# Gate logits on the vector engine instead of TensorE, and three PSUM banks instead of two for TensorE's small jobs

## The chip, the cores and the metric

One core of a Trainium2 chip runs the whole kernel. The metric is device time in microseconds. TensorE is called PE here, the vector engine DVE, the scalar engine ACT, GpSimd POOL and the queue of SyncE SP.

## The reference, cut to what matters

One transformer layer on 32 sequences of 64 tokens, 288 channels, 16 heads of 18, all in fp32. The condition vector gives six modulation vectors for each sequence. After attention comes a mixture of 4 experts, of which each token uses 2:

```
mod = silu(c) @ w_adaln + b_adaln            # shift, scale, gate, twice
h = ln(x) * (1 + sc_msa) + sh_msa
o = attention(h @ w_qkv + b_qkv) @ w_proj + b_proj
x = x + g_msa * o
xn = ln(x) * (1 + sc_mlp) + sh_mlp           # rows of 288
gate_logits = xn @ w_gate                    # 288 x 4
top 2 of 4, softmax over the two
moe = sum over the two of weight * (gelu(xn @ w1[e] + b1[e]) @ w2[e] + b2[e])
out = x + g_mlp * moe
```

What the change touches is `gate_logits`: for each of 2048 tokens four dot products of length 288.

## The kernel before, in words

The 2048 tokens are 16 tiles of 128 rows (two sequences each). All instructions of an engine stand in one written order; semaphores tie the engines together. There are three stages.

**Prologue.** The modulation is computed on PE (L1189), copied out by DVE (`modulation`, L849 and L852), written to DRAM and spread from there over the rows. POOL and DVE normalise the first four tiles (`norm1`).

**Attention, periods 0 to 15.** In period t PE computes the scores of tile t (`scores`, L1325), its weighted values (`weigh_values`, L1338), the maxima of tile t+1 (`max_scores` L1302, `move_max` L1312) and a list of jobs. A job writes one PSUM bank and another engine reads it out. The kinds are T1 (transposes of a normalised tile, L1196 and L1197), QK (14 matmuls at L1171 for two tiles, four of them for each two tiles), V (7 matmuls, L1171), OT (transposes of the attention output, L1196), PJ (output projection, 7 matmuls, L1171) and T2 (transposes of the second normalised tile, L1248). The jobs alternate between banks 2 and 3, and `job` lets PE wait until the job two before it has been read (`wait_read`). The T1 job counts as read at h1_ready, the OT job at ox_ready: both are set by DVE, by the last instruction of `lo_of_x` and `lo_of_o` (L891, L893). A T2 job is read out by ACT into `yT` (`evict_y`), and one period later `choose_logits` (L1275) multiplies `yT` with the four gate columns, six matmuls as the profile counts them, into columns of bank 0. DVE copies the four logits out (`keep_logits`, L960). In odd periods `select` (L971 to L981) then ranks the experts of two tiles, PE counts places (`count_places`, L1286 to L1290), and DVE turns them into row numbers (`route`, L988 to L1006).

DVE's order in an odd period t is: keep_logits(t-2), select, residual(t-1) (L937 to L943), normalise(t) (L927 to L931), neg_max(t+1) (L911), lo_of_x(t+3), add_max(t+1) (L919), norm2(t-1) (L951, L953), route, lo_of_o(t), lo_of_x(t+4). Even periods have keep_logits, neg_max, residual, normalise, add_max, norm2, lo_of_o.

PE's order in an odd period is: scores(t), choose_logits(t-2), QK, PJ(t-1), weigh_values(t), max_scores(t+1), T1, V, move_max(t+1), OT(t), count_places, T1, V, T2(t-1). In an even one: scores(t), choose_logits(t-2), QK, max_scores(t+1), PJ(t-1), QK, weigh_values(t), move_max(t+1), QK, OT(t), T2(t-1).

POOL makes normalised tiles ahead (L577 to L580), the inverse spread of norm2 (`inverse_spread`, L586 and L587) and, once the routes of two tiles are known, writes their rows to DRAM with four indirect DMAs (`send_rows`, L598).

**Experts.** When all rows have been written and padded, 17 items of 256 rows go through two matmul layers (L1422, L1435), PE almost without a pause.

Buffers that the change touches: `max_t`, the transposed maxima, is bank 1; `pj` has two slots; `yT` has two slots; `kT` is free until the first QK job has been read.

Of the kernel before, what the change touches and what calls it, by code (L numbers as in the profile page):

```python
# [31 lines left out]
P = 128  # L32
# [5 lines left out]
def adaln_moe_kernel(nc, x, cond, w_ada, b_ada, w_qkv, b_qkv, w_proj, b_proj, w_gate, w1, b1, w2, b2, out):  # L38
# [48 lines left out]
    with ctx:  # L87
# [3 lines left out]
        def sem(name):  # L91
# [3 lines left out]
        max_t = ps[:, 1, :].bitcast(BF16)  # L95
# [82 lines left out]
        yT = sb("yT", [P, 2, KT, P], FP32, sa)  # L178
# [6 lines left out]
        pj = sb("pj", [P, 2, C], FP32, sa)  # L185
# [6 lines left out]
        kTb = sb("kTb", [P, HG, CT], BF16, sa)  # L192
        sa.close()
# [46 lines left out]
        var2_ready, rstd2_ready, y2_ready, t2_done, yT_ready = map(  # L240
            sem, ("var2_ready", "rstd2_ready", "y2_ready", "t2_done", "yT_ready"))
        lg_done, lg_ready, rmax_ready, rexp_ready, sel_ready, rt_done, rt_read, route_ready, items_ready = map(
            sem, ("lg_done", "lg_ready", "rmax_ready", "rexp_ready", "sel_ready", "rt_done", "rt_read",
                  "route_ready", "items_ready"))
# [53 lines left out]
        PV, LGC, RTC = 0, 320, 352  # L298
# [24 lines left out]
        LAST = [("PJ", NT - 1), ("T2", NT - 1)]  # L323
        JOBS = FIRST + [job for t in range(NT) for job in own_jobs(t)] + LAST
        BANK = {job: 2 + n % 2 for n, job in enumerate(JOBS)}
# [343 lines left out]
        def _(act):  # L669
# [49 lines left out]
            def evict_y(t):  # L719
                act.wait_ge(t2_done, upto(t + 1))  # L720
                if t >= 2:
                    act.wait_ge(lg_done, upto(t - 1))
                bank = BANK["T2", t]
                copy(yT[:, t % 2, 0:KF], ps[:, bank, 0:KF * P].rearrange("p (k t) -> p k t", t=P))
                copy(yT[0:CR, t % 2, KF], ps[0:CR, bank, KF * P:KT * P]).then_inc(yT_ready, 1)

# [21 lines left out]
            start_counts(act, h1_hi, qk_read, v_ready, ox_hi, yT_ready, exp_done, rexp_ready, gelu_done, xT_hi, w1hi, w2hi)  # L748
            evict = {"T1": evict_x, "QK": evict_qk, "V": evict_v, "OT": evict_o, "T2": evict_y}
# [16 lines left out]
            evict_y(NT - 1)  # L766
# [39 lines left out]
        def _(dve):  # L806
# [59 lines left out]
            dve.wait_ge(consts_ready, 8)  # L866
            V.memset(wqk[RB:KB, REST, NH:2 * NH, HD:VW].bitcast(FP32), 0.5)
# [65 lines left out]
            def residual(t):  # L933

                dve.wait_ge(ld_mods2[t // 2 % 2], 16 * SEQS * (t // 4 + 1))
                dve.wait_ge(pj_done, upto(t + 1))
                V.tensor_tensor(pj[:, t % 2, :], ps[:, BANK["PJ", t], 0:C], mods2[:, t % TPC, 0, :], ALU.mult  # L937
                                ).then_inc(pj_read, 1)
                dve.wait_ge(pj_read, upto(t + 1))
                V.tensor_tensor(x_sb[:, t, :], x_sb[:, t, :], pj[:, t % 2, :], ALU.add).then_inc(x2_ready, 1)  # L940
# [15 lines left out]
            def keep_logits(t):  # L956

                dve.wait_ge(lg_done, upto(t + 1))
                at = LGC + E * (t % TPC)
                V.tensor_copy(logits[:, t % TPC, :], ps[:, PV, at:at + E]).then_inc(lg_ready, 1)  # L960
# [66 lines left out]
            def period(t):  # L1027

                u, even = t // 2 + 1, t % 2 == 0
                chosen = [w for w in range(NP) if select_period(w) == t]  # L1030
                if t >= 2:
# [43 lines left out]
            keep_logits(NT - 2)  # L1075
            keep_logits(NT - 1)
# [87 lines left out]
        def _(pe):  # L1164
# [34 lines left out]
            def wait_read(kind, n):  # L1199

                pe.wait_ge({"T1": h1_ready, "QK": qk_read, "V": v_ready, "OT": ox_ready, "PJ": pj_read,
                            "T2": yT_ready}[kind], upto(n + 1))
# [40 lines left out]
            def transpose_y(t):  # L1243

                pe.wait_ge(y2_ready, upto(t + 1))
                bank, rows = BANK["T2", t], y2[:, t % TPC, 0:C]
                for k in range(KF):
                    nc.tensor.transpose(ps[:, bank, P * k:P * (k + 1)], rows[:, P * k:P * (k + 1)], ident[:])  # L1248
                nc.tensor.transpose(ps[0:CR, bank, KF * P:KT * P], rows[:, KF * P:C], ident[:]).then_inc(t2_done, 1)

            issued = list()
            work = {"T1": transpose_x, "QK": project_qk, "V": project_v, "OT": transpose_o, "PJ": project_o,
                    "T2": transpose_y}
# [9 lines left out]
            def choose_logits(t, at_period):  # L1263

                pe.wait_ge(yT_ready, upto(t + 1))
                pe.wait_ge(o_ready, upto(at_period))
                if t > 0:
                    pe.wait_ge(lg_ready, upto(t))
                routed = [w for w in range(NP - 1) if select_period(w) < at_period]
                if routed:  # L1270
                    pe.wait_ge(rt_read, upto(len(routed)))
                at = LGC + E * (t % TPC)
                for k in range(KT):
                    rows = slice(0, P if k < KF else CR)
                    last = M(ps[:, PV, at:at + E], yT[rows, t % 2, k, :], wg[rows, k, :],  # L1275
                             start=(k == 0), stop=(k == KF))
                last.then_inc(lg_done, 1)

            def count_places(w):

                pe.wait_ge(sel_ready, upto(w + 1))
                if w < NP - 1:
                    pe.wait_ge(o_ready, upto(select_period(w) + 1))
                    pe.wait_ge(lg_ready, upto(select_period(w) - 1))
# [44 lines left out]
            def weigh_values(t):  # L1329

                pe.wait_ge(v_ready, upto(t + 1))
                pe.wait_ge(exp_done, upto(t + 1))
                if t > 1:
                    pe.wait_ge(lg_ready, upto(t - 1))
                for h in range(NH):
                    for q in range(SEQS):
                        rows = slice(N * q, N * (q + 1))
                        last = M(ps[rows, PV, VW * h:VW * (h + 1)], pT[rows, h % 4, h // 4, :],  # L1338
                                 va[rows, t % TPC, h, :], start=True, stop=True)
                last.then_inc(pv_done, 1)  # L1340

            def period(t):
# [3 lines left out]
                if t >= 2:  # L1346
                    choose_logits(t - 2, t)
# [33 lines left out]
                if t > 0:  # L1381
                    job("T2", t - 1)

            start_counts(pe, t1_done, qk_done, v_done, mx_done, mt_done, st_done, pv_done, ot_done, pj_done,
                         t2_done, lg_done, rt_done, t_done, s1_done, s2_done)
# [10 lines left out]
            pe.wait_ge(ld_small, 2 * 16)  # L1396
# [3 lines left out]
            choose_logits(NT - 2, NT)  # L1400
            job("T2", NT - 1)
            choose_logits(NT - 1, NT)
# [65 lines left out]
```

## Time and profile before

| what | value |
|---|---|
| median of 3 runs | 601.51 us (601.39 to 601.63) |
| the profiled execution's own time | 603.67 us |
| its span, first to last instruction | 601.9 us |
| granted TensorE clock, mean | 0.886 of full speed |
| PE busy, DVE busy | 503.9 us, 315.6 us |
| attention, periods 0 to 15 | from 60.8 us to about 294 us of the span |
| experts | from about 346 us to the end |

The span is the time between the first and the last instruction of one profiled execution. The profiled execution took 2.16 us more than the median of the timed ones, and 1.77 us of it lie outside the span. Busy times are of one engine each and overlap with those of others.

### The profile page before, as it was taken

How to read it: one execution, taken by the hardware profiler on the slowest of the kernel's cores; microseconds unless marked ns; L12 is line 12 of the kernel's file. 1: busy time of each engine (PE TensorE's matmuls, PEld its weight loads, DVE VectorE, ACT ScalarE, POOL GpSimd, SP SyncE). 2: the span in 40 equal slices, each digit the busy share in tenths (PEclk: the TensorE clock that was granted, in tenths of full speed). 3: DMA queues.
4: the chain of work that ended last, by engine and by line, in shares of the span. 5: the costliest groups of instructions: out<-in, count | busy, mean ns of one | idle time of the engine just before them, and what ended most of it. 6: DMA issues, size and time to landing. Idle time of an engine off the chain costs nothing.

```text
span 601.9 us, 15652 instructions
## 1 busy us (share of the span) xinstructions
PE 503.9 (84%) x5700; PEld 467.0 (78%) x5700; DVE 315.6 (52%) x834; ACT 232.9 (39%) x479; POOL 194.4 (32%) x232
## 2 busy tenths in 40 slices
PE   0937979797979797988548699998999999999991
PEld 0127968686868686877548699997999999999990
DVE  5272365555464636456564555457476555555551
ACT  1004423333334233435017464374764444444440
POOL 6045022363526251221432323123224223323331
PEclk9967879897799879985559999999999999999996
DMA  9585102915152313236346715245522222223220
GB/s 282 183 195 126 25 3 61 296 65 140 39 139 87 102 50 81 96 88 239 112 171 227 274 44 196 82 145 184 158 85 84 83 83 83 81 83 85 83 70 6
DMA packets 36468, 71.01 MB, mean 118 GB/s; under 512 B 4203, under 2 KB 24813, under 8 KB 36410
## 3 DMA queue, kind: packets, MB, share of 16 engines
q1 hardware_dynamic: 28802, 47.94, 28.7%
q0 software_dynamic: 5872, 20.06, 9.2%
q10 hardware_dynamic: 1736, 2.23, 1.2%
q8 instruction: 37, 0.61, 0.4%
q14 instruction: 21, 0.17, 0.1%
HBM read 49.27 MB, written 21.68 MB: 118 GB/s over the span
## 4 chain that ended last, share of the span: by engine, by line
PE 70%; DVE 10%; DMA 8%; issue 4%; POOL 3%; SPq 2%; ACT 1%; POOLq 0%; ACTq 0%; DVEq 0%
PE ps L1435 19%; PE ps L1422 19%; PE ps L1171 16%; PE ps L1338 5%; PE ps L1325 3%; DMA rows_scratch<-y,places 2%; PE ps L1275 2%; DMA w_ada_sb<-in_L_cond_b_adaln_dram 2%; PE ps L1189 2%; POOL rows_scratch L598 1%; DVE mpad L911 1%; PE ps L1196 1%; DMA rows_scratch<-pad_rows 1%; DVE qT L919 1%; DMA xr<-rows_scratch 1%
## 5 line engine op out<-in xcount | busy, mean ns | idle before, releaser
L1422 PE MATMUL ps<-xT,w1s 128*128 128x256 f32 (+1 forms) x1071 | 131.8, 284 | 8.7 <-DVE xT L1107 4.4
L1422 PEld LDWEIGHTS ps<-xT,w1s 128*128 128x128 f32 (+1 forms) x1071 | 130.0, 194 | 9.8 <-issue 5.0
L1435 PE MATMUL ps<-w2s,hs 128*128 128x288 f32 x918 | 127.6, 299 | 0.0
L1435 PEld LDWEIGHTS ps<-w2s,hs 128*128 128x128 f32 x918 | 123.6, 190 | 0.6 <-DVE hs L1122 0.3
L654 POOL DMA_INDIRECT out_dram<-y_out,item_to x34 | 40.0, 1177 | 164.4 <-DVE y_out L1141 149.5
L1122 DVE TENSOR_TENSOR hs<-h,hs 128x512 fp32r<-128x512 f32 (+1 forms) x85 | 52.5, 637 | 56.2 <-ACT hs L785 56.1
L1171 PE MATMUL ps<-h,wqk 128*128 128x256 f32 (+1 forms) x448 | 70.2, 317 | 1.5 <-DVE h L893 1.5
L1171 PEld LDWEIGHTS ps<-h,wqk 128*128 128x128 f32 (+1 forms) x448 | 64.9, 221 | 2.3 <-issue 1.9
L784 ACT ACT_TABLE_LOAD x17 | 21.8, 1283 | 109.7 <-PE ps L1422 109.7
L784 ACT ACTIVATE h<-ps 128x512 f32<-128x512 f32 (+1 forms) x85 | 47.6, 559 | 15.2 <-PE ps L1422 8.2
L648 POOL DMA_INDIRECT acc<-out_dram,next_w x34 | 41.6, 1223 | 28.3 <-issue 28.3
L598 POOL DMA_INDIRECT rows_scratch<-y,places x32 | 35.6, 1112 | 46.2 <-issue 45.7
L785 ACT ACTIVATE hs<-ps 128x512 fp32r<-128x512 f32 (+1 forms) x85 | 47.7, 561 | 0.0
L586 POOL TENSOR_SCALAR rstd<-mv 128x1 f32<-128x1 f32 x16 | 3.7, 231 | 114.1 <-DVE mv L943 114.0
L1132 DVE TENSOR_TENSOR y_add<-ps,b_b 128x288 f32<-128x288 f32 x34 | 15.6, 458 | 47.1 <-PE ps L1435 47.0
L1171 PE MATMUL ps<-wv,h 128*128 128x288 f32 (+1 forms) x112 | 25.3, 382 | 16.8 <-DVE ox L893 15.3
L1338 PEld LDWEIGHTS ps<-va,pT 64*64 64x64 f32 x1024 | 34.2, 146 | 2.5 <-issue 1.6
L1338 PE MATMUL ps<-va,pT 64*64 64x19 f32 x1024 | 35.8, 216 | 0.0
L1171 PEld LDWEIGHTS ps<-wv,h 128*128 128x128 f32 (+1 forms) x112 | 21.0, 253 | 18.9 <-DVE ox L893 17.0
L911 DVE TENSOR_REDUCE mpad<-ps 128x16 bf16<-128x1024 f32 x16 | 19.6, 1228 | 26.3 <-PE ps L1302 26.3
L679 ACT ACTIVATE h<-ps 128x256 fp32r<-128x256 f32 (+1 forms) x32 | 8.7, 325 | 50.7 <-PE ps L1197 50.7
L577 POOL TENSOR_SCALAR y<-x_sb,mv,rstd 128x288 f32<-128x288 f32 x14 | 19.0, 1361 | 22.3 <-DMA mods<-mods_scratch 22.0
(176 smaller groups left out, 695.1 us busy)
## 6 DMA issues: line engine op xcount, KB each, us to landing
mods<-mods_scratch SPq DMA_DIRECT2D x16, 432.0 KB, 5.9
xr<-rows_scratch SPq DMA_DIRECT2D x18, 360.0 KB, 3.4
w_raw<-in_L_cond_w_dram SPq DMA_DIRECT2D x4, 1296.0 KB, 8.6
item_g<-rows_scratch SPq DMA_DIRECT2D x17, 288.0 KB, 4.2
mods<-mods_scratch SPq DMA_DIRECT2D x16, 288.0 KB, 6.9
w_raw<-in_L_cond_w_dram SPq DMA_DIRECT2D x4, 1152.0 KB
rows_scratch<-pad_rows SPq DMA_DIRECT2D x5, 648.0 KB, 7.6
x_sb<-in_x_dram SPq DMA_DIRECT2D x4, 576.0 KB, 15.4
```

The source lines that it names most:

```text
L577: link(nc.gpsimd.tensor_scalar(y, x_sb[:, t, :], mv[:, t, 0:1], rstd[:, t:t + 1], ALU.subtract, ALU.mult))
L598: nc.gpsimd.indirect_dma_start(rows_dram, bass.IndirectOffsetOnAxis(ap=places[:, choice, i, 0:1], axis=0), y2[:, i, :], None).then_inc(row ...
L648: nc.gpsimd.indirect_dma_start(acc[:, i, :], None, out_rows, bass.IndirectOffsetOnAxis(ap=next_w[:, i, E:E + 1].bitcast(I32), axis=0), bou ...
L654: nc.gpsimd.indirect_dma_start(out_rows, bass.IndirectOffsetOnAxis(ap=item_to[:, i:i + 1], axis=0), y_out[:, i, :], None, bounds_check=T - ...
L784: nc.scalar.activation(h32[:, p % 2, 0:w], pair_slot(p), ACT.Gelu_apprx_tanh)
L785: nc.scalar.activation(hs[:, 0, 2 * p:2 * p + w // IR, :], pair_slot(p).rearrange("p (j t) -> p j t", t=IR), ACT.Gelu_apprx_tanh).then_inc ...
L911: V.tensor_reduce(mpad[:].rearrange("p g (i w) -> p g i w", w=HW)[:, :, :, HD], ps[:, 4:8, HG * N:2 * HG * N].rearrange("p i (g k) -> p g ...
L1122: V.tensor_tensor(lo, h32[:, p % 2, 0:w], hi, ALU.subtract).then_inc(h_ready, 1)
L1171: last = M(out_ap, stat(rows, a), mov(rows, b), start=(n == 0), stop=(n == len(PAIRS) - 1))
L1338: last = M(ps[rows, PV, VW * h:VW * (h + 1)], pT[rows, h % 4, h // 4, :], va[rows, t % TPC, h, :], start=True, stop=True)
L1422: last = M(unit_slot(j), w1s[e % 2][rows, a, j, :], xT[rows, b, :], start=(k == 0), stop=(k == len(PAIRS) - 1))
L1435: last = M(ps[:, 4 + i, 0:C], hs[:, a, j, rows], w2s[e % 2][:, b, j, :], start=(j == 0 and k == 0), stop=(j == HJ - 1 and k == 2))
```

## The change

The four gate columns are spread over all 128 partitions once, in the prologue. DVE writes `gate_rep` (in `kT`): for each of the 288 channels and 4 experts the gate value repeated 128 times. PE transposes this with 12 transposes into banks 0 to 3, so that each partition holds all four gate columns as rows of 288, and ACT copies them to `gate_w`. PE waits for that copy before its first T1 job.

In the periods, T2, `evict_y`, `choose_logits` and `keep_logits` are gone. In their place DVE runs `gate(t-1)` right after `norm2(t-1)`: four `tensor_tensor_reduce` instructions, each multiplying the 288 values of a row with one gate column and summing them into one logit. Each is linked to the next by a semaphore wait.

PE's jobs turn over banks 1, 2 and 3, and a job waits for the third job before it instead of the second. `max_t` moves from bank 1 to the second half of bank 4. `pj` has one slot. `weigh_values` waits for the route's reading of bank 0 instead of for the logits.

```diff
-        max_t = ps[:, 1, :].bitcast(BF16)
+        max_t = ps[:, 4, 256:512].bitcast(BF16)
...
-        yT = sb("yT", [P, 2, KT, P], FP32, sa)
+        gate_w = sb("gate_w", [P, E, C], FP32, sa)
+        gated = sb("gated", [P, C], FP32, sa)
...
-            if t > 0:
-                jobs.append(("T2", t - 1))
...
-        BANK = {job: 2 + n % 2 for n, job in enumerate(JOBS)}
+        BANK = {job: 1 + n % 3 for n, job in enumerate(JOBS)}
...
+            act.wait_ge(gw_done, 1)
+            copy(gate_w[:], ps[:, 0:E, 0:C]).then_inc(gw_ready, 1)
...
+            dve.wait_ge(ld_small, 2 * 16)
+            V.tensor_copy(gate_rep[:, 0:KF], wg[:, 0:KF].unsqueeze(3).broadcast_to([P, KF, E, P]))
+            V.tensor_copy(gate_rep[0:CR, KF], wg[0:CR, KF].unsqueeze(2).broadcast_to([CR, E, P])).then_inc(gw_spread, 1)
...
+            def gate(t):
+
+                dve.wait_ge(gw_ready, 1)
+                dve.wait_ge(y2_ready, upto(t + 1))
+                for e in range(E):
+                    last = V.tensor_tensor_reduce(gated[:], y2[:, t % TPC, 0:C], gate_w[:, e, :], 1.0, 0.0,
+                                                  ALU.mult, ALU.add, logits[:, t % TPC, e:e + 1])
+                    if e < E - 1:
+                        link(last)
+                last.then_inc(lg_ready, 1)
...
-                if t >= 2:
-                    keep_logits(t - 2)
...
                 if t > 0:
                     norm2(t - 1)
+                    gate(t - 1)
...
-                if len(issued) > 2:
-                    wait_read(*issued[-3])
+                if len(issued) > 3:
+                    wait_read(*issued[-4])
...
+            pe.wait_ge(gw_spread, 1)
+            pe.wait_ge(sT_ready, 1)
+            for e in range(E):
+                for k in range(KF):
+                    nc.tensor.transpose(ps[:, e, P * k:P * (k + 1)], gate_rep[:, k, e, :], ident[:])
+                last = nc.tensor.transpose(ps[:, e, KF * P:C], gate_rep[0:CR, KF, e, :], ident[0:CR, 0:CR])
+            last.then_inc(gw_done, 1)
+            pe.wait_ge(gw_ready, 1)
```

## Rows read from the trace of the kernel before

**Rows 1.** The page: busy us (share) xinstructions; granted clock in 40 slices, tenths.
```profile
PE 503.9 (84%) x5700; PEld 467.0 (78%) x5700; DVE 315.6 (52%) x834; ACT 232.9 (39%) x479; POOL 194.4 (32%) x232
...
PEclk9967879897799879985559999999999999999996
```

**Rows 2.** Busy time by stretch (pairs of periods): busy and instructions per engine, granted clock, DMA.
```profile
87.10:117.20 30.10, 25.62 (x452) 23.28 (x451) 16.57 (x53) 10.39 (x25) 6.70 (x12) 0.90 0.53 147
...
180.60:209.55 28.95, 24.45 (x448) 22.15 (x447) 16.60 (x53) 10.39 (x25) 12.54 (x18) 0.91 0.30 88
...
209.55:241.90 32.35, 28.05 (x448) 25.54 (x448) 16.14 (x53) 10.39 (x25) 12.52 (x18) 0.82 0.28 80
```

**Rows 3.** Waits of PE, 60 to 295 us: total us, times, longest.
```profile
PE ps L1171 <- DVE ox L893: 17.1, 7, 2.7
```

**Rows 4.** Timeline, even period t=8 and start of t=9: start, us, engine, line, tile [idle].
```profile
182.75 1.92 PE L1171 MATMUL ps<-h,wqk 128*128 128x256 f32 x14
...
192.52 0.52 DVE L953 SCALAR_TENSOR_TENSOR y<-y,rstd,mods 128x288 f32<-128x288 f32 x1
...
193.18 0.41 PE L1248 MATMUL ps<-ident,y 128*128 128x128 f32 x2 [1.04 <-DVE y L953]
...
193.84 0.28 DVE L893 TENSOR_TENSOR ox<-ps,ox 32x128 fp32r<-32x128 f32 x1
...
194.62 0.92 PE L1275 MATMUL ps<-wg,yT 128*128 128x4 f32 x6
...
197.26 1.10 PE L1171 MATMUL ps<-wp,ox 128*128 128x288 f32 x7
```

**Rows 5.** Timeline, odd period t=9 and start of t=10.
```profile
200.38 0.26 DVE L927 RECIPROCAL rden<-ps 128x16 f32<-128x16 f32 x1 [0.25 <-PE ps L1338]
...
204.30 0.52 DVE L953 SCALAR_TENSOR_TENSOR y<-y,rstd,mods 128x288 f32<-128x288 f32 x1
...
206.94 2.05 PE L1171 MATMUL ps<-wv,h 128*128 128x288 f32 x7 [2.72 <-DVE ox L893]
...
207.35 0.28 DVE L893 TENSOR_TENSOR h<-ps,h 32x128 fp32r<-32x128 f32 x1
...
212.62 3.35 PE L1171 MATMUL ps<-h,wqk 128*128 128x256 f32 x14
```

**Rows 6.** Prices: lines L940, L953 (ns min/median/max), and single instructions of the timeline.
```profile
L940 DVE TENSOR_TENSOR x_sb<-x_sb,pj x16: 458/458/459, 77.9 to 296.6; 128x288 f32<-128x288 f32 x16
...
L953 DVE SCALAR_TENSOR_TENSOR y<-y,rstd,mods x16: 517/519/929, 82.9 to 301.6; 128x288 f32<-128x288 f32 x16
...
205.63 0.14 DVE L997 TENSOR_REDUCE r_ends<-r_masked 128x2 f32<-128x8 f32 x1
...
82.38 1.10 POOL L579 TENSOR_TENSOR y<-y,mods 128x288 f32<-128x288 f32 x1
...
182.01 1.03 ACT L736 ACTIVATE pT<-ps 128x1024 f32<-128x1024 f32 x1 [0.77 <-PE ps L1325]
```

**Rows 7.** Timeline of the prologue, 32 to 55 us.
```profile
32.34 0.07 DVE L867 MEMSET wqk<- 2x16 f32 x1
...
40.23 0.69 PE L1196 MATMUL ps<-ident,y 128*128 128x128 f32 x2 [2.78 <-POOL y L580]
...
41.74 0.42 DVE L891 TENSOR_TENSOR h<-ps,h 128x256 fp32r<-128x256 f32 x1 [2.06 <-ACT h L679]
...
53.19 0.44 PE L1196 MATMUL ps<-ident,y 128*128 128x128 f32 x2 [0.85 <-ACT qTb L704]
...
54.47 3.24 PE L1171 MATMUL ps<-wv,h 128*128 128x288 f32 x14 [0.73 <-DVE h L893]
```

**Rows 8.** Timeline of the last periods, and the chain of waits behind them.
```profile
280.16 0.28 DVE L893 TENSOR_TENSOR ox<-ps,ox 32x128 fp32r<-32x128 f32 x1
...
283.65 2.05 PE L1171 MATMUL ps<-wp,ox 128*128 128x288 f32 x7
...
298.24 11.00 DMA rows_scratch<-y,places
```

More of the change, by code:

```diff
@@ L184, in adaln_moe_kernel @@
         ox = sb("ox", [P, 2, 5, P], FP32R, sa)
-        pj = sb("pj", [P, 2, C], FP32, sa)
+        pj = sb("pj", [P, C], FP32, sa)
         assert 9 * C + KT * B <= TPC * 3 * C
@@ L192, in adaln_moe_kernel @@
         kTb = sb("kTb", [P, HG, CT], BF16, sa)
+        gate_rep = kT[:].rearrange("p g t -> p (g t)")[:, 0:KT * E * P].rearrange(
+            "p (k e q) -> p k e q", k=KT, e=E)
         sa.close()
@@ L239, in adaln_moe_kernel @@
             sem, ("ot_done", "ox_hi", "ox_ready", "pj_done", "pj_read", "x2_ready"))
[L240 to L244, printed above, removed]
+        var2_ready, rstd2_ready, y2_ready = map(sem, ("var2_ready", "rstd2_ready", "y2_ready"))
+        gw_spread, gw_done, gw_ready, lg_ready = map(sem, ("gw_spread", "gw_done", "gw_ready", "lg_ready"))
+        rmax_ready, rexp_ready, sel_ready, rt_done, rt_read, route_ready, items_ready = map(
+            sem, ("rmax_ready", "rexp_ready", "sel_ready", "rt_done", "rt_read", "route_ready", "items_ready"))
         w1hi, w1_ready, w2hi, w2_ready, t_done, xT_hi, xT_ready, next_kept = map(
@@ L296, in spare @@
             return ap[:, C:CX].rearrange("p (r n) -> p r n", n=CR)
-        PV, LGC, RTC = 0, 320, 352
+        PV, RTC = 0, 320
         def own_jobs(t):
@@ L717, in evict_o @@
                 hi_of_tile(ox[:, t % 2], BANK["OT", t]).then_inc(ox_hi, 1)
-            def evict_y(t):
-                act.wait_ge(t2_done, upto(t + 1))
-                if t >= 2:
[L722 to L725, printed above, removed]
             def weigh_choice(w):
@@ L746, in w2_hi @@
                 copy(w2s[e % 2][:, 0], w2_raw[:]).then_inc(w2hi, 1)
[L748 to L749 removed]
+            start_counts(act, h1_hi, qk_read, v_ready, ox_hi, exp_done,  rexp_ready, gelu_done, xT_hi, w1hi, w2hi)
+            evict = {"T1": evict_x, "QK": evict_qk, "V": evict_v, "OT": evict_o}
+            act.wait_ge(gw_done, 1)
+            copy(gate_w[:], ps[:, 0:E, 0:C]).then_inc(gw_ready, 1)
             for kind, n in FIRST:
@@ L936, in residual @@
                 dve.wait_ge(pj_done, upto(t + 1))
-                V.tensor_tensor(pj[:, t % 2, :], ps[:, BANK["PJ", t], 0:C], mods2[:, t % TPC, 0, :], ALU.mult
+                V.tensor_tensor(pj[:], ps[:, BANK["PJ", t], 0:C], mods2[:, t % TPC, 0, :], ALU.mult
                                 ).then_inc(pj_read, 1)
                 dve.wait_ge(pj_read, upto(t + 1))
-                V.tensor_tensor(x_sb[:, t, :], x_sb[:, t, :], pj[:, t % 2, :], ALU.add).then_inc(x2_ready, 1)
+                V.tensor_tensor(x_sb[:, t, :], x_sb[:, t, :], pj[:], ALU.add).then_inc(x2_ready, 1)
                 dve.wait_ge(x2_ready, upto(t + 1))
@@ L954, in norm2 @@
                                        ALU.mult, ALU.add).then_inc(y2_ready, 1)
[L956 to L960, printed above, removed]
+            def gate(t):
[7 more added lines that the diff above has]
+                last.then_inc(lg_ready, 1)
             def select(w):
@@ L1074, in _ @@
             norm2(NT - 1)
-            keep_logits(NT - 2)
-            keep_logits(NT - 1)
+            gate(NT - 1)
             select(NP - 1)
@@ L1199, in wait_read @@
             def wait_read(kind, n):
-                pe.wait_ge({"T1": h1_ready, "QK": qk_read, "V": v_ready, "OT": ox_ready, "PJ": pj_read,
-                            "T2": yT_ready}[kind], upto(n + 1))
+                pe.wait_ge({"T1": h1_ready, "QK": qk_read, "V": v_ready, "OT": ox_ready, "PJ": pj_read}[kind],
+                           upto(n + 1))
             def transpose_x(t):
@@ L1241, in project_o @@
                              lambda r, b: wp[r, b, :]).then_inc(pj_done, 1)
[L1243 to L1249, printed above, removed]
             issued = list()
-            work = {"T1": transpose_x, "QK": project_qk, "V": project_v, "OT": transpose_o, "PJ": project_o,
-                    "T2": transpose_y}
+            work = {"T1": transpose_x, "QK": project_qk, "V": project_v, "OT": transpose_o, "PJ": project_o}
             def job(kind, n):
@@ L1258, in job @@
                 issued.append((kind, n))
-                if len(issued) > 2:
-                    wait_read(*issued[-3])
+                if len(issued) > 3:
+                    wait_read(*issued[-4])
                 work[kind](n)
[L1263 to L1277, printed above, removed]
             def count_places(w):
                 pe.wait_ge(sel_ready, upto(w + 1))
-                if w < NP - 1:
-                    pe.wait_ge(o_ready, upto(select_period(w) + 1))
-                    pe.wait_ge(lg_ready, upto(select_period(w) - 1))
+                pe.wait_ge(o_ready, upto(min(select_period(w) + 1, NT)))
                 o = [ps[:, PV, RTC + E * k:RTC + E * (k + 1)] for k in range(3)]
@@ L1332, in weigh_values @@
                 pe.wait_ge(exp_done, upto(t + 1))
-                if t > 1:
-                    pe.wait_ge(lg_ready, upto(t - 1))
+                routed = len([w for w in range(NP) if select_period(w) < t])
+                if routed > 0:
+                    pe.wait_ge(rt_read, upto(routed))
                 for h in range(NH):
@@ L1380, in period @@
                     job("V", 2 * u + 1)
-                if t > 0:
-                    job("T2", t - 1)
             start_counts(pe, t1_done, qk_done, v_done, mx_done, mt_done, st_done, pv_done, ot_done, pj_done,
-                         t2_done, lg_done, rt_done, t_done, s1_done, s2_done)
+                         rt_done, t_done, s1_done, s2_done)
+            pe.wait_ge(gw_spread, 1)
[6 more added lines that the diff above has]
+            pe.wait_ge(gw_ready, 1)
             for kind, n in FIRST:
@@ L1399, in _ @@
             job("PJ", NT - 1)
-            choose_logits(NT - 2, NT)
-            job("T2", NT - 1)
-            choose_logits(NT - 1, NT)
             count_places(NP - 1)
```

7 lines of the change are left out of this document (1 added, 6 removed).

## The prediction

> **What bounds the kernel now.** I read the page first, then the stretches, PE's waits, and the timeline of one pair of periods. PE is busy 84% of the span; in the experts' stage (the last 22 slices or so) its granted clock is full and nothing of the change reaches it, so whatever is won has to be won before that. In the attention stage the clock changes between its levels from slice to slice, and DVE is busy only about half of the time [rows 1]. The pairs of periods from 87.1 to 241.9 us (five of them, the first, the shortest and the last stand in the rows) take 30.96 us on average, from 28.95 at a mean clock of 0.91 to 32.35 at 0.82: the spread is the clock's [rows 2]. The longest wait of PE there is the one for the last DVE instruction of `lo_of_o`, at a V job: 17.1 us in 7 waits, up to 2.7 us each [rows 3]. Six of them are V(t+2) jobs of odd periods, one the last PJ.
>
> The timeline shows what the two sides do. In the even period t=8 the first QK starts at 182.75, norm2 ends at 193.04, T2 follows after 1.04 us of idle, then scores, logits, QK, and PJ at 197.26. PJ needs `lo_of_o`, ended at 194.12, so here PE's own queue decides [rows 4]. In the odd period DVE starts normalise at 200.38, when the weighted values are done, and runs practically without a gap until the last `lo_of_x` ends at 207.63. PE waits 2.72 us for `lo_of_o`, because V's bank was OT's, and resumes at the low clock (2.05 us for 7 matmuls against 1.10 for the 7 of PJ) [rows 4, 5]. So an odd period is DVE-bound for its last 7.25 us, and the change puts work just there.
>
> **The price of `gate`.** The trace has no multiply-and-sum. Nearest is a DVE multiply or add of 128x288 from SBUF, 458 ns; with a per-partition scalar 517 ns, and 0.55 us from start to start when linked. The longest of L953 took 929 ns, beside POOL's two-source L579, which itself took 1.10 us. The smallest DVE instructions take 0.14 us [rows 6]. Bounds: 4 x 0.49 = 1.96 us (458 ns and 0.03 for the link), and 4 x 0.96 = 3.8 us. I take 0.57 each, the plain multiply plus somewhat less than one smallest instruction for writing the sum: 2.3 us a period. Below 458 ns I see no way, as the streams are the same.
>
> Two rules of the Trainium skill bear on this. That the multiply with a scalar took 517 ns and not about 760 [rows 6] speaks against this one: "Vector Engine (DVE) Microarchitecture Reference", section "Points that are easy to get wrong", says that the scalar-tensor-tensor layout with two SBUF sources that are not bf16 runs at half rate. By that rule the sum below would be a rival's, not mine. And "VectorE: DVE Perf Modes", section "Two Vector instructions with no wait between them", says that an operation that writes out its accumulator is two instructions; by that the price would be up to 0.63 us each, 2.5 instead of 2.3. No row here has an accumulator.
>
> **Even to odd.** T2 with its wait and the logits leave PE's queue: PE would be ready for PJ at about 197.26 - 1.5 - 0.9 = 194.9. DVE: norm2 ends 193.04, plus 2.3, plus the 0.72 of `lo_of_o` is 196.1, PJ at about 196.15. PJ moves 1.1 us forward, and DVE, not PE, is late there (idle of PE about 1.2 us) [rows 4]. If the price were 1.96, it would be 1.45. `select` no longer waits for logits; it fits between `lo_of_o` and residual, beside the 1.1 us of PJ, and residual has slack until the weighted values are done.
>
> **Odd to even.** Normalise starts 1.1 us earlier. DVE's chain of 7.25 grows by 2.3. The third bank lets V(t+2) go when the V before it has been read, long before; V and the scores of t+1 run in the shadow of the DVE chain, T2 and the logits are gone. What now stops PE is the first QK, which needs the last `lo_of_x` by its data and OT's bank. Before, QK started 4.1 us after that instruction in the short pair (28.95 + 182.75 = 211.70 against 207.63; in the pair of the rows 212.62); after, 0.1 us. So this crossing gives 4.0 - 2.3 = 1.7. PE is then idle for about 3.6 us (an estimate: the 2.7 of now, plus 2.3 of `gate` and 0.7 for the last `lo_of_x`, less about 1.1 for V and 1.0 for the scores), longer than the 2.7 now, after which the clock fell. So I let it fall again: the QK group then takes 3.35 us instead of 1.92, 1.4 us lost [rows 4, 5]. Before, V, T2 and scores ran at the low level; they were in the 4.1.
>
> A pair gains 1.1 + 1.7 - 1.4 = 1.4 us; with six pairs 8.4, and I take 8.0, as the pair of periods 0 and 1 has neither logits nor the first T2.
>
> **Prologue.** The spread copies stand ahead of the memsets at 32.34: 1536 columns at about 1.1 to 1.6 ns (L940 with and without its fixed part), 1.9 us. Then 12 transposes, at 0.3 us at the low clock 3.6 us; ACT copies 1152 columns, by the 1.03 us for 1024 about 1.15 us. Sum about 39.0; T1(0) takes 1.1 us more, T1(1) waits for POOL until 40.23 in any case. DVE has 2.06 us of idle before 41.74 to take in its own 1.9. So it is just hidden; I take 0.3 us (0 to 1.5). If POOL's work did not cover it, all of 3.5 us would show. In the first jobs PE waits 0.85 us at 53.19 for the reading of the job two before, and 0.73 at 54.47 behind it; with three banks V(0) can start at 53.2, and V runs less at the low clock (3.24 us for 14 matmuls, against 2 x 1.1): 1.2 to 2.1, I take 1.7. Net gain 1.4 [rows 7].
>
> **Last periods.** In 12 to 15 no T1 is left. Crossing 12 to 13 gives 1.1 as above; at 14 to 15 PJ(14) started 3.2 us after `lo_of_o` ended (280.44 to 283.65), so it gives 3.2 - 2.3 = 0.9, and 13 to 14, of the same make, as much. The chain of period 15 up to `route` gets 2.3 with nothing to set against it. Sum 0.6 gained. Behind it the landing of the scattered rows, 11.00 us, sets the last route's scatter, and so the padding, the rows of item 1 and the experts; `gate(15)` and the route of the last pair end in its shadow (`route` about 1 us earlier or later changes nothing) [rows 8]. The four scatters of POOL are issued while DVE runs the chain as now; norm2 of the even period follows POOL's inverse spread by 1.9 us at least, also when the scatters start 4 us later against the next QK.
>
> **Other edits at nothing.** One slot of `pj`: both instructions are DVE's, with a wait between them already (L937, L940). `max_t` in bank 4: it is written after the maxima were read, and read before the next scores. ACT loses two copies a period and was idle more than half of it [rows 2]. `weigh_values` waits for a route read a period before. If one of these bit, each microsecond would count 16 times.
>
> **Sum.** 1.4 + 8.0 + 0.6 = 10.0 us. From the profiled execution's 603.67: 593.7; it stands 2.16 above the median of 601.51, so the median comes to 591.5. The price of `gate` counts about 16 times (twice in six pairs, four times at the end): at 1.96 us 586, at 2.7 us 598. That is this case's own range, 586 to 598.
>
> **Rivals.**
> - The multiply-and-sum takes the place of the PE wait and more (slower side). It decides from about 2.9 us a period on (10.0 / 16 over 2.3). At twice the streaming time, 0.76 + 0.03 each, 3.15 us: 10.0 - 16 x 0.85 = -3.6, 605. At 3.8 us it would be 615. The place is the chain between norm2 and the next QK. For it: the 929 ns of L953; against: 15 other L953 at about 517, and POOL is idle during the odd chain [rows 6].
> - The clock: with 3.6 us of idle in each pair, and 1.2 more, each pair is like the one at 0.82: 3.4 us above the short pair instead of 2.0 on average, 6 x 1.4 = 8.4 lost, 600 [rows 2].
> - The clock doesn't fall at the QK, since less idle comes in one piece than I think: 8.4 more gained, 583.
> - The change hardly acts, because the chain behind the last scatter (11.00 us of landing) takes up or gives back a few microseconds: 601 [rows 8].
>
> **Chances.** Forecast 0.55, dear multiply-and-sum 0.17, low clock 0.12, clock kept 0.08, hardly acting 0.08. Faster by over 0.2% (1.2 us, about what a measurement of this kernel tells from no change) 0.77, within 0.06, slower 0.17. The range 584 to 603 leaves out some 0.2: the dear case beyond break-even, and most of the kept clock.
>
> **What would show it.** In the trace of after: four instructions of 0.5 to 0.6 us behind L953's successor and 64 in all; no PE wait for `lo_of_o` at a V job, but one of 3 to 4 us at the first QK of even periods, behind `lo_of_x`, and one of about 1.2 us at the PJ of odd ones; pairs of 27.5 to 31 us; the scores of period 0 about 1.4 us earlier. PE's and ACT's busy time fall, DVE's rises by about 35 us. Wrong would be: instructions above 0.7 us, pairs not shorter than before with the first QK at the low clock throughout, or an attention stage that ends 10 us earlier with a total that doesn't.

## The result, and the profile after

The kernel with the change takes 582.08 us (581.13 to 582.62, 4 runs), the one before 601.57 us (601.39 to 604.04, 4 runs) beside it: 0.9665 of before, with an interval of 0.9636 to 0.9694. It gains 19.5 us. Forecast were 10.0 us and 591.5, with 584 as the lower end: the direction was right, the size too small by half, and the time lies outside the range.

The page of the profiled execution (581.13 us, span 579.3), to set beside [rows 1]. Its last line is the chain of work that ended last, by engine:

```profile
PE 473.2 (82%) x5568; PEld 445.1 (77%) x5568; DVE 344.4 (59%) x948; ACT 225.3 (39%) x448; POOL 194.7 (34%) x232
...
PEclk9958979887979798955589799898999999999997
...
PE 61%; DVE 17%; issue 7%; DMA 6%; POOL 5%; SPq 2%; ACT 1%; DVEq 0%; POOLq 0%
```

On that chain PE had 70% and DVE 10% before. PE lost 30.7 us of busy time. The removed matmuls and transposes are a part of that; another is that the same matmuls run less at the low clock. DVE gained 28.8 us. The five pairs from scores(2) to scores(12), before (first fence, the whole stretch; three of its pairs are in [rows 2]) and after, with busy us and instructions of PE, PEld, DVE, ACT and POOL, then the granted clock:

```profile
87.10:241.90 154.80, 132.74 (x2236) 120.72 (x2236) 82.14 (x265) 51.94 (x125) 59.65 (x86) 0.85 0.37 105
```

```profile
79.19:103.97 24.78, 21.69 (x431) 20.03 (x430) 17.76 (x52) 9.32 (x21) 5.34 (x10) 0.93 0.35 92
103.97:134.86 30.89, 24.43 (x431) 22.75 (x430) 21.30 (x71) 9.38 (x21) 14.79 (x20) 0.83 0.61 174
134.86:161.33 26.47, 21.62 (x430) 19.98 (x429) 18.94 (x65) 9.33 (x21) 12.84 (x18) 0.94 0.43 120
161.33:189.17 27.84, 22.28 (x431) 20.64 (x430) 20.12 (x68) 9.32 (x21) 12.68 (x18) 0.88 0.32 92
189.17:217.00 27.83, 22.06 (x431) 20.42 (x430) 20.55 (x68) 9.33 (x21) 12.69 (x18) 0.88 0.32 92
79.19:217.00 137.81, 112.09 (x2147) 103.83 (x2146) 98.66 (x320) 46.69 (x105) 58.34 (x84) 0.89 0.41 116
```

The five pairs fell from 154.80 to 137.81 us: 17.0 us, 3.4 a pair, where 1.4 were forecast. One pair, the second, hardly fell: 30.89 us against 31.10. PE's waits from 55 to 275 us of after (total us, times, longest), to set beside [rows 3]:

```profile
PE ps L1170 <- DVE h L889: 21.9, 6, 4.2
PE ps L1170 <- DVE ox L889: 14.3, 9, 4.2
PE ps L1284 <- DVE mpad L907: 4.8, 6, 1.9
```

The wait for `lo_of_o` at V is gone; PE now waits for `lo_of_x` at the first QK of even periods, and for `lo_of_o` at PJ (6.0 us of the 14.3 in the five pairs, the rest in the last periods). The timeline of PE, period 7 to the start of 8:

```profile
153.89 1.17 PE L1170 MATMUL ps<-wp,ox 128*128 128x288 f32 x7 [1.05 <-DVE ox L889]
...
160.23 1.17 PE L1170 MATMUL ps<-wv,h 128*128 128x288 f32 x7
161.33 1.06 PE L1297 MATMUL ps<-qT,kT 32*64 32x64 f32 x64
166.60 3.33 PE L1170 MATMUL ps<-h,wqk 128*128 128x256 f32 x14 [4.21 <-DVE h L889]
```

V has no wait in front and runs at the high level, 1.17 us, where it took 2.05 [rows 5]. The stall has moved two pieces of work further, to QK, and takes 4.21 us; QK follows it at the low level, 3.33 us against 1.93 for such a group in period 7. And `gate` itself, by its line (ns min/median/max, first and last start),

```profile
L957 DVE CUSTOM_DVE_ANT_0 gated<-y,gate_w x64: 457/458/1020, 78.6 to 280.6; 128x288 f32<-128x288 f32 x64
L957 DVE DVE_READ_ACCUMULATOR2_ANT logits<- x64: 75/82/85, 79.0 to 281.0; 128x1 f32 x64
```

and the first two in the timeline of period 7:

```profile
161.67 0.46 DVE L957 CUSTOM_DVE_ANT_0 gated<-y,gate_w 128x288 f32<-128x288 f32 x1
162.05 0.08 DVE L957 DVE_READ_ACCUMULATOR2_ANT logits<- 128x1 f32 x1
162.17 0.46 DVE L957 CUSTOM_DVE_ANT_0 gated<-y,gate_w 128x288 f32<-128x288 f32 x1
```

A multiply-and-sum takes 458 ns, just as the plain add of [rows 6], and a second instruction of 82 ns writes the sum, most of it inside the first one's time. From start to start it is 0.50 us, so four are 2.0 us where I had taken 2.3.

### The profile page after: what moved, and what is told of

It is laid out like the page before. It is cut to its first block, busy times and chain, and to the rows that moved or that the text cites. A ratio compares the mean times of both kernels' runs of the same rounds, so it can differ in the third digit from the quotient of the medians.

```text
span 579.3 us, 15427 instructions
## 1 busy us (share of the span) xinstructions
PE 473.2 (82%) x5568; PEld 445.1 (77%) x5568; DVE 344.4 (59%) x948; ACT 225.3 (39%) x448; POOL 194.7 (34%) x232
## 4 chain that ended last, share of the span: by engine, by line
PE 61%; DVE 17%; issue 7%; DMA 6%; POOL 5%; SPq 2%; ACT 1%; DVEq 0%; POOLq 0%
PE ps L1408 20%; PE ps L1395 20%; PE ps L1170 11%; PE ps L1311 5%; DVE gated L957 4%; POOL rows_scratch L598 2%; DMA w_ada_sb<-in_L_cond_b_adaln_dram 2%; DVE y L949 2%; PE ps L1195 2%; DVE mpad L907 1%; DVE y L947 1%; DMA rows_scratch<-pad_rows 1%; DVE qT L915 1%; DMA xr<-rows_scratch 1%; PE ps L1188 1%
## 5 line engine op out<-in xcount | busy, mean ns | idle before, releaser
L1395 PE MATMUL ps<-xT,w1s 128*128 128x256 f32 (+1 forms) x1071 | 133.8, 287 | 9.4 <-issue 5.0
L1395 PEld LDWEIGHTS ps<-xT,w1s 128*128 128x128 f32 (+1 forms) x1071 | 131.9, 196 | 10.5 <-issue 5.7
L1170 PEld LDWEIGHTS ps<-h,wqk 128*128 128x128 f32 (+1 forms) x448 | 63.9, 217 | 25.1 <-DVE ox L889 22.6
L1170 PE MATMUL ps<-wp,ox 128*128 128x288 f32 (+1 forms) x112 | 24.3, 369 | 14.3 <-DVE ox L889 14.3
L957 DVE CUSTOM_DVE_ANT_0 gated<-y,gate_w 128x288 f32<-128x288 f32 x64 | 30.4, 474 | 4.3 <-DVE y L949 0.5
L1170 PEld LDWEIGHTS ps<-wp,ox 128*128 128x128 f32 (+1 forms) x112 | 20.4, 247 | 16.1 <-issue 11.5
L703 ACT ACTIVATE kT<-ps 128x512 f32<-128x512 f32 x16 | 9.6, 597 | 57.3 <-PE ps L1170 57.3
```

The costliest lines, as they stand in the source:

```text
L957: last = V.tensor_tensor_reduce(gated[:], y2[:, t % TPC, 0:C], gate_w[:, e, :], 1.0, 0.0, ALU.mult, ALU.add, logits[:, t % TPC, e:e + 1])
L1170: last = M(out_ap, stat(rows, a), mov(rows, b), start=(n == 0), stop=(n == len(PAIRS) - 1))
L1395: last = M(unit_slot(j), w1s[e % 2][rows, a, j, :], xT[rows, b, :], start=(k == 0), stop=(k == len(PAIRS) - 1))
```

## The experiments

**Each half of the change alone.** The first kernel is the one before with three banks and nothing else; the second is the change with two banks.

```diff
# third bank alone, on the kernel before
-        max_t = ps[:, 1, :].bitcast(BF16)
+        max_t = ps[:, 4, 256:512].bitcast(BF16)
-        BANK = {job: 2 + n % 2 for n, job in enumerate(JOBS)}
+        BANK = {job: 1 + n % 3 for n, job in enumerate(JOBS)}
-                    wait_read(*issued[-3])
+                    wait_read(*issued[-4])
# gate on DVE alone: the kernel after, with BANK and wait_read as before
```

> The kernel before with the three banks alone (T2, the logits on PE and keep_logits stay). Theory: the third bank moves PE's wait for lo_of_o from V to T2 in six crossings, so V (2.05 us at the low clock) leaves the path, and the prologue gives 2 us: 6 x 1.6 + 2 = about 12 us, 590. Rival (the gate on DVE is what brings the time, the banks are only its helper): 598 or more.

> The changed kernel with two banks again (the gate stays on DVE). Theory: even to odd gives 1.4 us a pair, odd to even loses 2.0 and gives 1.7 for T2 and the logits, no gain in the prologue: about 1.1 x 6 = 7 us, 594 to 595. Rival (the third bank hardly matters): within 3 us of the changed kernel, 585.

Third bank alone: 589.31 us (585.0 to 591.38), 0.979 of before (0.9733 to 0.9847; before took 603.81 beside it). Gate alone: 589.36 us (585.33 to 591.16), 0.9757 (0.9691 to 0.9824). The bank gained 14.5 us where 12 were expected, and PE's wait went from V to T2 as expected; the gate came out 5 us better than expected, halfway to the rival's 585. (Beside the four groups of runs the kernel before took 601.57, 603.81, 602.07 and 600.92, so times of different groups compare to within a few us.) Each half alone gives some 14.5 us, and with the other one already in it gives 7.2: the two don't add up, as each removes part of the same loss. PE's first wait in the two kernels, third bank alone and then gate alone:

```profile
PE ps L1248 <- DVE ox L893: 12.3, 6, 2.2
```

```profile
PE ps L1170 <- DVE ox L889: 37.1, 14, 4.8
```

With two banks and gate on DVE each of the six V waits for OT's bank behind the longer chain, 4.0 to 4.9 us each and 27.8 us of the 37.1 in the line; the other eight waits, 0.3 to 2.1 us each, are PJ's. The five pairs there took 149.31 us at a clock of 0.84. Still this kernel is faster than before. I put that down to T2 ahead of scores and `choose_logits` behind them, which no longer stand in PE's queue; no run takes them out alone.

**The price of gate doubled, and gate taken off the chain.** The first computes each logit twice (the same value again). The other, gate late, issues the same four instructions at the end of DVE's period, behind `lo_of_o` and, in odd periods, the last `lo_of_x`.

```diff
# twice
-                for e in range(E):
+                for n in range(2 * E):
+                    e = n % E
# late
                     norm2(t - 1)
-                    gate(t - 1)
...
                 if not even and u + 1 < NP:
                     lo_of_x(2 * u + 3)
+                if t > 0:
+                    gate(t - 1)
```

> The changed kernel with its four multiply-and-sum instructions issued twice (same results): 2.0 us more in each DVE chain. Theory: each microsecond of the price counts 16 times (both crossings of six pairs, four at the end): 582 + 32 = 614. Rival (one of the two crossings has slack, or the clock takes some of it): 594 to 604.

> The changed kernel with gate(t-1) at the end of DVE's period, behind lo_of_o and the last lo_of_x. Theory: the 2.0 us leave the chain that QK waits for in odd periods; in even ones they delay select and residual instead of PJ, which gives nothing: 6 x 2.0 and 2 at the end, 582 - 14 = 568. Rival (the lower time comes from the clock and PE's queue, DVE's chain is no longer the bound): 579 to 582.

Twice: 623.81 us (622.2 to 627.72), 1.0342 of before (1.0284 to 1.0401), above the theory's 614 as well as the rival's range. Over the change that is 41.7 us for 16 x 2.0 = 32 us of added DVE work: a microsecond of gate counted 20.9 times, not 16. Late: 557.53 us (556.07 to 561.81), 0.9267 of before (0.92 to 0.9334), 24.5 us faster than the change and better by 10 than expected. The five pairs of the two, twice and then late (the profiled execution of twice took 627.72 us, 3.9 more than its median):

```profile
81.64:253.17 171.53, 128.87 (x2147) 120.09 (x2146) 120.63 (x406) 46.84 (x105) 59.43 (x86) 0.79 0.32 93
```

```profile
82.81:206.00 123.19, 105.42 (x2147) 98.14 (x2146) 98.69 (x333) 46.75 (x105) 59.17 (x84) 0.94 0.46 130
```

The work is the same in both but for gate's second four and its place. The granted clock goes from 0.79 to 0.94 as PE waits less, and PE's busy time with it, from 128.87 to 105.42 us. The wait for `lo_of_x` fell from 32.2 us in 6 to 6.9 us in 4. So DVE's chain is charged for twice: once by its length and once by the clock.

**Which place of gate costs.** Late in odd periods only, or in even ones only.

```diff
-                    gate(t - 1)
+                    if even:              # late in odd periods (not even: late in even ones)
+                        gate(t - 1)
...
+                if t > 0 and not even:    # (and even)
+                    gate(t - 1)
```

> The change with the four multiply-and-sum instructions of odd periods moved behind the last lo_of_x, in even periods left where they are. Theory A (each place of gate sits on a chain of its own and counts by its 2.0 us): the odd place is ahead of the first QK, where PE waited 4.2 us; 8 x 2.0 = 16 less a little given back, so most of the 24.5 us that moving all of them gave: 566 (562 to 571). PE's wait for lo_of_x at the first QK falls from 4.2 to about 2.2 us. Theory B (only the two together matter, since the clock stays up only when both waits are short): 575 or more, and with the other half alone likewise.

> The change with the four multiply-and-sum instructions of even periods moved behind lo_of_o, in odd periods left where they are. Theory A: this place is ahead of PJ of the odd period, where PE waited only 1.05 to 2.26 us for lo_of_o, so no more than that can be won: 8 x 1.2 = 10 us, 572 (568 to 577); PE's wait for lo_of_o goes, that for lo_of_x at the first QK stays at 4.2 us. Theory B (only the two together matter, by the clock): 578 or more.

Late in odd periods: 562.53 us (561.25 to 567.03), 19.5 less than the change. Late in even ones: 576.24 us (573.95 to 579.46), 5.8 less (ratios to before 0.936, 0.9293 to 0.9428, and 0.9583, 0.9518 to 0.9647). Both lie in the ranges of theory A. Together they make 25.4, against the 24.5 of both moved at once: the two places add up, so theory B falls. The waits of PE, late in odd and then late in even periods:

```profile
PE ps L1173 <- DVE ox L889: 13.2, 8, 2.6
PE ps L1173 <- DVE h L889: 10.4, 6, 2.1
```

```profile
PE ps L1173 <- DVE h L889: 21.3, 6, 4.2
PE ps L1287 <- DVE mpad L907: 13.9, 8, 2.1
```

In odd periods gate was ahead of the first QK: the wait there fell from 21.9 to 10.4 us, each of its six about 2 us shorter, the length of gate. In even ones the wait for `lo_of_o` went, but the next of DVE's results, the negated maxima, is late by 1.6 to 2.1 us instead. Of the 8 x 2.0 = 16 us of work moved there, only 5.8 are gained.

**The clock apart from the waits.** Idle matmuls, which compute nothing that is used, fill a wait of PE: 28 ahead of the first QK of the change, 18 at the V wait of the kernel before.

```diff
+                for k in range(n):
+                    M(ps[:, bank, 0:256], wqk[:, 0, 0:4, :].rearrange("p h w -> p (h w)"),
+                      wqk[:, 0, 4:12, :].rearrange("p h w -> p (h w)"), start=True, stop=True)
```

> The changed kernel with 28 idle matmuls (128x128 on 256 columns of constant weights, into a bank that nobody reads any more, results unused) between scores and the first QK of six even periods, where PE waits for DVE. Theory: the stall makes the clock fall, and the low spell costs about 2 us a pair; with the clock kept up the first QK takes 1.9 us instead of 3.3: 6 x 1.9 = 11 us, 571. Rival (the clock is not what sets the pairs): the time stays at 582 or rises by what the filler delays.

> The kernel before with 18 such matmuls between T1 and V of six odd periods, where PE waits 2.7 us for lo_of_o, into bank 1 once max_t has been read. Theory: the spread of the pairs (28.95 to 32.35) is the clock's alone, and with it kept up a pair takes 27.5: 6 x 3.4 = 20 us, 581. Rival: 598 or more, the pairs' spread has another cause.

In the change it did nothing, as the rival had it and not the theory (571): 581.43 us (580.48 to 583.0). In the kernel before it gave 14.4 us, of 20 expected: 587.64 us (585.34 to 589.27), 0.9752 (0.9719 to 0.9784; before 602.07). Pairs of each kernel, and all five of the first; before filled and then the change filled:

```profile
142.03:169.61 27.58, 25.20 (x466) 23.16 (x465) 17.15 (x53) 10.30 (x26) 12.72 (x18) 1.00 0.42 114
169.61:197.19 27.58, 25.22 (x466) 23.16 (x465) 17.11 (x53) 10.31 (x26) 12.70 (x18) 1.00 0.31 94
197.19:226.51 29.32, 26.68 (x466) 24.53 (x465) 17.35 (x53) 10.30 (x26) 12.71 (x18) 0.94 0.30 88
...
83.80:226.51 142.71, 130.11 (x2326) 120.02 (x2325) 84.21 (x265) 51.59 (x126) 58.87 (x85) 0.96 0.39 112
```

```profile
135.51:165.65 30.14, 28.07 (x459) 26.28 (x458) 20.81 (x70) 9.38 (x21) 13.46 (x18) 0.83 0.38 105
...
221.53:246.24 24.71, 23.17 (x453) 21.50 (x452) 18.34 (x66) 8.19 (x17) 6.00 (x10) 1.00 0.34 104
```

With its V wait filled, the kernel before does two of its pairs in 27.58 us at a full clock, with not one instruction of use removed. The five came to 142.71 us instead of 154.80: on average 2.4 us of a pair's 30.96 was the low clock behind that one wait. In the change the first wait was filled and the clock then fell at the next one, PJ's for `lo_of_o`:

```profile
154.38 1.64 PE L1171 MATMUL ps<-wp,ox 128*128 128x288 f32 x7 [2.07 <-DVE ox L890]
```

Behind it the clock was at the low level from about 155 to 165 us, and the pair took 30.14.

**The price with the clock filled.** The twice kernel with 42 idle matmuls ahead of QK, and the late one with 13:

> The changed kernel with the four instructions issued twice and 42 idle matmuls at the first QK. Theory: with the clock kept up the added 2.0 us a period cost 16 times their length, 32 us over the filled kernel with four (603 if that is 571); the rest of the 42 us that doubling cost without filler was the clock's. Rival: again 42 us, 613, then the chains count more often than I think.

> Gate at the end of the period and 13 idle matmuls at the first QK of even periods, where PE still waits 2.1 us. Theory: 6 x 1 us less than without filler, 551. Rival: no gain, since only three of the six crossings lost the clock there; 557 or some more.

620.65 us (618.48 to 621.64) and 560.99 us (559.47 to 561.8). The theory missed both: the first is 39.2 us above the filled change, not 32, and the second is 3.5 us slower than without filling, on the rival's side. One filled wait keeps the clock up only up to the next wait, as above; and in the late kernel, at a clock of 0.97 in the five pairs, they took 122.43 us against 123.19. I read from it that the idle matmuls themselves cost nearly what the clock gave; where the 3.5 us came from was not followed. The last two kernels fill both waits: 28 and 14 idle matmuls (ahead of QK and ahead of PJ of odd periods) with gate once, 42 and 28 with gate twice.

> The change with idle matmuls in both waits of PE: 28 ahead of the first QK of even periods, 14 ahead of the PJ of odd ones; they compute nothing that is used. Theory A (what is left of the low clock in the pairs comes from these two waits): the five pairs at a clock of 0.97 or more and about 25.5 us each instead of 27.56; 6 x 2 = 12 less, 569 to 573. Theory B (what the clock gives is eaten by the idle matmuls' overhang, and by DVE's chain, which doesn't care about PE's clock): 578 to 583.

> As the one before, with each gate of eight multiply-and-sum instructions instead of four and 42 and 28 idle matmuls. Against the one before it shows what a microsecond of gate costs where the clock doesn't follow: theory A (the price counts 16 times and the rest of the measured 20.9 per us was the clock): 16 x 2.0 = 32 us more; theory B (the chain itself stretches by more, through what runs beside POOL or through ACT): 38 us or more.

577.52 us (576.24 to 579.02), just outside both expectations, and 611.96 us (609.12 to 613.79), between the two theories (32 and 38 us more) and nearer to the first. Four of the five pairs of each ran at a full clock, here gate once and then twice:

```profile
81.14:106.64 25.50, 24.98 (x473) 23.64 (x472) 19.05 (x56) 9.34 (x21) 5.55 (x11) 1.00 0.38 106
...
139.21:164.68 25.47, 24.95 (x472) 23.64 (x471) 19.25 (x65) 9.32 (x21) 12.58 (x18) 1.00 0.45 124
164.68:191.34 26.66, 25.45 (x473) 23.77 (x472) 20.47 (x68) 9.32 (x21) 13.15 (x18) 1.00 0.33 97
191.34:217.98 26.64, 25.45 (x472) 23.73 (x471) 20.46 (x68) 9.33 (x21) 13.15 (x18) 1.00 0.32 96
```

```profile
83.84:112.82 28.98, 28.46 (x500) 27.05 (x499) 22.70 (x72) 9.33 (x21) 5.43 (x11) 1.00 0.39 104
...
147.82:177.77 29.95, 28.81 (x501) 27.11 (x500) 23.63 (x83) 9.33 (x21) 13.17 (x18) 1.00 0.39 106
177.77:208.41 30.64, 28.77 (x501) 27.10 (x500) 24.18 (x84) 9.33 (x21) 13.15 (x18) 1.00 0.29 84
208.41:239.07 30.66, 28.81 (x500) 27.13 (x499) 24.17 (x84) 9.32 (x21) 13.18 (x18) 1.00 0.30 84
```

At a full clock the second gate adds 3.5, 4.5, 4.0 and 4.0 us to these pairs, 4.0 on average, which is 2 x 2.0: each gate counts once. (The pair left out ran at 0.84 and 0.90 and grew by 2.4.) In all the second gate added 34.4 us for 32. Without the idle matmuls a pair grew by (171.53 - 137.81) / 5 = 6.7 us for the same 4.0, and the total by 41.7. The difference, 7 us, I take as the clock's share in the slope of 20.9.

The gain of the change in a pair can now be split into clock and work, on the third and fourth pair, which ran at a full clock in both filled kernels. There the kernel before took 27.58 us twice and the change 25.47 and 26.66. As run, they took 32.30 and 28.95 before and 26.47 and 27.84 after. So the low clock cost these pairs 3.0 us on average before and 1.1 after: of the 3.5 us gained in each, 2.0 are clock and 1.5 shorter work. The idle matmuls can overhang the waits, so each full-clock figure is an upper bound, and the split is good to half a microsecond or so: the unfilled first pair of the change took 24.78 at 0.93, the filled one 25.50. The fifth pair of the kernel with the third bank alone ran at a full clock without any filling, here behind its fourth:

```profile
169.26:198.45 29.19, 25.57 (x448) 23.53 (x448) 16.42 (x54) 10.38 (x25) 12.48 (x19) 0.88 0.29 88
198.45:224.71 26.26, 22.72 (x449) 20.83 (x448) 16.92 (x54) 10.38 (x25) 12.83 (x19) 1.00 0.33 98
```

At a full clock it is as short as the same pair of the filled change, 26.64; at 0.88 the change takes 27.84 for the fourth against its 29.19. I read from it that in a pair the bank shortens the work, and that gate on DVE pays where the clock is low, since less of PE's work is stretched. One pair each stands behind that, so it is argued, not shown.

## Why the prediction came out as it did

**Right.** Where the waits would go: there is none at V; PJ of odd periods waits 0.77 to 2.26 us in the five pairs, 1.2 on average (forecast 1.2); the first QK behind `lo_of_x` waits 3.65 us on average (21.9 in 6; forecast 3 to 4), 1.8 in the first pair and 4.2 in four of the six. Behind it the QK group took 3.33 us in two of the six (forecast 3.35), and 2.05 to 2.95 in the others. The gate table hides in the prologue. `select`, `pj` with one slot, `max_t` in bank 4 and the bank of `weigh_values` show no wait up to the last period.

**Wrong, step by step.**

- *"A pair gains 1.1 + 1.7 - 1.4 = 1.4 us."* This is the step that failed most; a pair gained 3.4. The terms 1.1 and 1.7 were worked out on the short pair, 28.95 us, whose low-clock stretch was short. The 1.4 of low clock at QK was then charged, and the result subtracted from the average pair, 30.96. The 2.0 us between them [rows 2] are themselves low clock, behind the V wait which the change removes, as the filled kernel before shows (2.4 us a pair). The first QK group itself had run low in three of six pairs already: it took 2.63 us on average before and 2.85 after, so that only 0.2 of the 1.4 came on top. The loss was booked at its new place without being taken off at the old. From the short pair the same terms give 28.95 - 2.8 + 1.4 = 27.55 us; the price at 2.0 instead of 2.3 takes off 0.6: 26.95. The pairs of after but the second average (137.81 - 30.89) / 4 = 26.73. The reading fits; that this is the whole of it rests on one baseline pair.
- *"I take 0.57 each ... 2.3 us a period."* Measured 0.50 and 2.0, the lower of the two bounds but for 0.01. (That the smallest DVE instructions take 0.14 us was misread: a MEMSET in [rows 7] takes 0.07.) That is 0.6 a pair, 3.0 in the five.
- *"norm2 of the even period follows POOL's inverse spread by 1.9 us at least."* Not so in the pair at t=4 and 5, the 30.89 one. POOL, behind four scatters and the inverse spread of eight tiles, gave `rstd` late, and its two-source work then ran beside gate. DVE, then POOL of that stretch:

```profile
120.06 0.52 DVE L947 SCALAR_TENSOR_TENSOR y<-x_sb,mv,mods 128x288 f32<-128x288 f32 x1 [0.67 <-POOL rstd L587]
...
121.83 1.02 DVE L957 CUSTOM_DVE_ANT_0 gated<-y,gate_w 128x288 f32<-128x288 f32 x1
...
122.89 0.92 DVE L957 CUSTOM_DVE_ANT_0 gated<-y,gate_w 128x288 f32<-128x288 f32 x1
```

```profile
121.72 0.81 POOL L578 TENSOR_TENSOR y<-y,mods 128x288 f32<-128x288 f32 x1
...
122.62 0.89 POOL L579 TENSOR_TENSOR y<-y,mods 128x288 f32<-128x288 f32 x1
```

  At 30.89 us it is 3.9 longer than the 26.95 worked out above, while the other four together are 0.9 shorter: 5 x 26.95 + 3.9 - 0.9 = 137.8, the measured stretch. The same pair was the longest of the five in all nine further kernels with gate on DVE and three banks (27.62 us late, 32.57 with both waits filled), but the second shortest with the third bank alone (27.05) and the shortest with gate alone (28.90); why it takes both halves is open.
- *The tail, at 0.6 with everything behind the last scatter in the shadow of a landing of 11.00 us [rows 8].* From the first QK of period 12 to the last even scatter after gave 1.2. Then the shadow was not there: the rows of the scatters landed sooner, so that POOL's wait for them ended at 283.85, and the route ended no sooner, its last step on DVE starting at 284.05. POOL there:

```profile
275.14 1.80 POOL L598 DMA_INDIRECT rows_scratch<-y,places  x1 [0.30 <-issue]
...
283.85 0.54 POOL L593 COPY y<-y 128x64 f32<-128x64 f32 x2 [5.97 <-DMA rows_scratch<-y,places]
285.28 1.09 POOL L598 DMA_INDIRECT rows_scratch<-y,places  x1 [0.89 <-POOL y L593]
```

  Before, that wait was 8.41 us, until 309.39. The stretch from the scatters to item 1 of the experts is 3.0 us shorter. Why the rows landed sooner no run tells. It does not hang on the gate alone: POOL's wait was 6.04 us with the third bank alone, 6.07 with gate alone and 8.39 with gate late.
- *The prologue, 1.4.* Measured 2.0 from the copy of the modulation to scores(0): V takes 2.29 us for its 14 matmuls instead of 3.24 [rows 7].
- *"in the experts' stage (the last 22 slices or so) its granted clock is full."* It is the last 17 or so, from about 346 us of 601.9, and the clock there is 0.97. Nothing in the sum rests on it.

From scores(0) to the first QK of period 12, the stretch for which 8.0 us were forecast, the gain was 16.7: 2.7 in periods 0 and 1, 17.0 in the five pairs, and 3.0 off again, as in the change the wait of the last crossing lies behind scores(12). With the 2.0 of the prologue, the 1.2 and the 3.0 of the tail that makes 22.9. The span fell by 22.6 us and the medians by 19.5: the profiled execution of before took 2.1 us more than its median, that of after 0.95 less. The rest within the spans lies in two stretches which the change does not touch: the modulation took 3.2 us less and the experts 3.5 more. The matmuls in both are the same; those of the modulation took 526 ns (median) after and 926 before. Over the eleven kernels with gate on DVE the modulation's first copy started anywhere from 21.3 to 24.8 us. So I put neither down to the change; that it is only the clock is argued, not shown.

**The rivals.** The clock was the right thing to doubt and was doubted on the wrong side: the forecast allowed 8.4 us more to be lost or won by it, with more chance on the loss. It did fall at QK, as the forecast said, and yet the larger part of what a pair won is clock, as far as the split goes (2.0 us of 3.5). The rival of the kept clock had 583, next to the measured 582.08, but that is luck: it wanted the clock not to fall at the QK, and the clock fell there. The dear multiply-and-sum is out: it takes 458 ns, and norm2's multiply with a scalar 519 ns (median), the same as before. By the rule of half rate in the Trainium skill ("Vector Engine (DVE) Microarchitecture Reference", section "Points that are easy to get wrong") it would be about 0.76 us each, an estimate; neither instruction bears the rule out, and the measurement decides. The Trainium skill's other rule, of an accumulator written by a second instruction ("VectorE: DVE Perf Modes", section "Two Vector instructions with no wait between them"), shows in the 64 rows of 82 ns. Most of that second one lies inside the first's time: from start to start it is 0.50 us, against 0.49 for a linked plain add, so it adds 0.01 and not 0.08. That the change hardly acts is out by the 19.5 us.

## What to carry to other kernels

In these kernels most stalls of TensorE were paid for twice, by their length and by the low clock of what followed. When a change moves a stall, take the low-clock loss off at the old place before booking it at the new, and work from one baseline pair, not from the shortest for the terms and the average for the sum. And look for work on the bounding engine that nobody waits for soon: here the change with gate behind `lo_of_x` and `lo_of_o` takes 557.53 us, 0.9267 of before, with the same instructions. What must finish first should be issued first.

## What the hardware showed beyond that

- An instruction on DVE with two sources of 128x288 takes 0.46 us alone and 0.92 to 1.02 us beside a two-source one of POOL, above. It met only two or so of the 64 (the mean is 474 ns). norm2's multiply took 0.93 to 0.94 us in four of the even periods, against 0.52 in all odd ones.
- In the change, filling one stall with idle matmuls did not keep the clock up; it moved the fall to the next wait. With both filled, five of the six pairs from scores(2) to scores(14) ran at 1.00 and the change won another 4.6 us by work that computes nothing.
- A wait of some 2 us was followed by either level: in the late kernel QK took 3.33 us behind a wait of 2.08, and with gate late in odd periods only 1.91 behind 1.93. What decides between them no run here tells.
